# w3 made ternary by one sign and one combined operation, and another order around Wo's tiles

## The diff under test

A w3 strip `v` now gets one sign on ScalarE, `sb = Sign(v + t)` (through the bias), and one VectorE instruction that reads the strip itself: `min(v > t, sb)`, which is 1, 0 or -1. Before, `w3t` held twice that value, so the epsilon of the last layernorm changes from four times eps to eps. The strip buffer is released by the VectorE instruction and no longer by the sign. VectorE, not ScalarE, now waits for the store of the previous w3 strip. In the Wo stage, ScalarE's bias of the residual goes ahead of the eviction of the transposes, one of VectorE's absolute sums goes ahead of the residual addition, the others go ahead of the next tile's third statistic, and ScalarE's absolute sums ahead of its last copy. The thresholds' small matmuls and the signs and additions of the first four strips are placed at other tiles. At the start, V's first tile goes ahead of the transposes of the second tile.

```diff
@@ -462,6 +462,8 @@
                 elif SC.rows[p][0] == "g":
                     who, c = G3_NTH[SC.rows[p][1]]
                     sp.wait_ge(c_g3[who], c)
+                elif SC.rows[p][0] == "w":
+                    sp.wait_ge(c_q, SC.signs[SC.rows[p]])
                 else:
                     sp.wait_ge(c_sgn, SC.signs[SC.rows[p]])
                 sl = SC.slot[n]
@@ -470,7 +472,7 @@
             for i in range(NT):
                 if i == 9:
                     load_strip(0)
-                if i == 14:
+                if i == 13:
                     load_strip(1)
                 load_pieces(("b", i))
             for n in range(2, len(SC.rows)):
@@ -596,7 +598,9 @@
                 mm.then_inc(a_pv, 1)
 
             t1(0)
-            for i in range(NT):
+            v_unit(0)
+            t1(1)
+            for i in range(1, NT):
                 if i + 1 < NT:
                     t1(i + 1)
                 v_unit(i)
@@ -731,6 +735,10 @@
 
             xn2 = xnb
             for i in range(1, NT):
+                if i == 11:
+                    pe.wait_ge(b_xnt, 20)
+                    pe.wait_ge(g_sum, 1)
+                    pe.matmul(bank(5, 0, 1), onesf, gsum[:, 0:1], start=True, stop=True).then_inc(g_mm, 1)
                 if i == 1:
                     pe.wait_ge(t_o, 64)
                     pe.wait_ge(t_m, 64)
@@ -743,10 +751,7 @@
                 if i == 1:
                     pe.wait_ge(t_x, 64)
                     pe.wait_ge(t_st, 60)
-                if i == 10:
-                    pe.wait_ge(b_xnt, 18)
-                    pe.wait_ge(g_sum, 1)
-                    pe.matmul(bank(5, 0, 1), onesf, gsum[:, 0:1], start=True, stop=True).then_inc(g_mm, 1)
+                if i == 11:
                     pe.wait_ge(g_thr, 1)
                 t2(i - 1, (5, 6))
 
@@ -758,12 +763,14 @@
             for k, tb in PLAIN:
                 if (k, tb) == (0, 0):
                     pe.wait_ge(b_xnt, 24)
-                if (k, tb) == (0, 1):
+                if (k, tb) == (0, 0):
+                    pe.wait_ge(b_cp, 60)
+                    sum_mm(4, 1)
+                if (k, tb) == (1, 0):
+                    pe.wait_ge(g_thr, 2)
+                if (k, tb) == (1, 1):
                     pe.wait_ge(b_xnt, 30)
-                    sum_mm(5, 1)
-                if (k, tb) == (1, 1):
                     t2(15, (3, 7))
-                    pe.wait_ge(g_thr, 2)
                 if (k, tb) == (0, 3):
                     pe.wait_ge(b_xnt, 32)
                 if k == 0 and tb < 3:
@@ -1002,31 +1009,30 @@
                     w = 2
                     if k == 0:
                         act.wait_ge(g_thr, 3)
-                    after(act, w_st, 16 * k)
-                    dst = w3t
-                act.activation(dst, src, AF.Sign, bias=thr[:, 2 * w:2 * w + 1],
-                               saturate=False if kind == "w" else None)
+                if kind == "q":
+                    act.activation(dst, src, AF.Sign, bias=thr[:, 2 * w:2 * w + 1])
                 after(act, c_q, c - 1)
-                act.activation(sb, src, AF.Sign, bias=thr[:, 2 * w + 1:2 * w + 2]).then_inc(c_sgn, 1)
+                b = 2 * w + (1 if kind == "q" else 0)
+                act.activation(sb, src, AF.Sign, bias=thr[:, b:b + 1]).then_inc(c_sgn, 1)
 
             for b in range(4):
                 copy_o(0, b)
             use_pieces(("b", 0))
             for i in range(1, NT + 1):
                 rstd_o(i - 1)
+                x_bias(i - 1)
                 if i >= 2:
                     evict2(i - 2)
-                x_bias(i - 1)
+                if i in (12, 14, 16):
+                    signs(("q", (i - 12) // 2))
                 if i < NT:
                     copy_o(i, 0)
                     copy_o(i, 1)
                 rstd_x1(i - 1)
                 if i < NT:
                     copy_o(i, 2)
+                    use_pieces(("b", i))
                     copy_o(i, 3)
-                    use_pieces(("b", i))
-                if i in (12, 15):
-                    signs(("q", i // 15))
 
 
             def sigmoid0(k, tb):
@@ -1066,13 +1072,9 @@
                 act.activation(src, src, AF.Abs, accum_out=gcol[:, 176 + k:177 + k]).then_inc(c_g3[1], 1)
 
             sigmoid0(0, 0)
-            sigmoid0(0, 1)
-            signs(("q", 2))
-            sigmoid0(0, 2)
-            sigmoid0(1, 0)
+            signs(("q", 3))
             evict2(15)
-            signs(("q", 3))
-            for k, tb in PLAIN[4:]:
+            for k, tb in PLAIN[1:]:
                 sigmoid0(k, tb)
             for m in range(1, NPAIR):
                 w3 = Q3_AT.get(m, [])
@@ -1108,7 +1110,7 @@
 
             def rstd_d(t):
                 act.wait_ge(d_st, t + 1)
-                act.activation(lnv[0], mv[0][:, 1:2], AF.Ln, bias=eps_ln4).then_inc(d_ln, 1)
+                act.activation(lnv[0], mv[0][:, 1:2], AF.Ln, bias=eps_ln).then_inc(d_ln, 1)
                 act.wait_ge(d_ln, t + 1)
                 act.activation(rstd[0], lnv[0], AF.Exp, scale=-0.5).then_inc(d_r, 1)
 
@@ -1139,8 +1141,8 @@
             dve.memset(gcol, 0.0)
             dve.memset(onesf, 1.0).then_inc(setup, 1)
 
-            def use_pieces(place):
-                for n in PC.of(place, "D"):
+            def use_pieces(place, lo=0, hi=9):
+                for n in PC.of(place, "D")[lo:hi]:
                     k = PC.rows[n][2]
                     dve.wait_ge(r_ld[PC.slot[n]], 16 * PC.use[n])
                     dve.reduce_sum(gcol[:, k:k + 1], ring[PC.slot[n]], axis=AXL.X,
@@ -1274,25 +1276,33 @@
                 dve.tensor_scalar(xnb[i % 2], ob[i % 2], mv2[:, 0:1], rstd2,
                                   OP.subtract, OP.mult).then_inc(b_xn, 1)
 
+            def add_plain(k):
+                dve.wait_ge(c_sgn, k + 1)
+                dve.tensor_tensor(qop[0][k], qop[0][k], sb, OP.add).then_inc(c_q, 1)
+
             for b in range(3):
                 stat_o(0, b)
             use_pieces(("b", 0))
             for i in range(1, NT + 1):
-                if i == 11:
+                if i == 12:
                     threshold(0, 5, 1)
                 stat_o(i - 1, 3)
                 aggr_o(i - 1)
                 neg_mean(i - 1)
+                if i < NT:
+                    use_pieces(("b", i), 0, 1)
+                else:
+                    threshold(1, 4, 2)
                 x1_tile(i - 1)
                 if i < NT:
                     stat_o(i, 0)
                     stat_o(i, 1)
-                if i == NT:
-                    threshold(1, 5, 2)
                 norm2(i - 1)
+                if i in (12, 14):
+                    add_plain((i - 12) // 2)
                 if i < NT:
+                    use_pieces(("b", i), 1)
                     stat_o(i, 2)
-                    use_pieces(("b", i))
                 if i == 15:
                     dve.wait_ge(r_act, NRA)
                     dve.wait_ge(r_dve, NRD)
@@ -1302,18 +1312,18 @@
                     dve.wait_ge(r_act, PC.cnt[last]["A"])
                     dve.wait_ge(r_dve, PC.cnt[last]["D"])
                     dve.reduce_sum(gsum[:, 0:1], gcol[:, 0:88], axis=AXL.X).then_inc(g_sum, 1)
-                if i in (12, 15):
-                    s = i // 15
-                    dve.wait_ge(c_sgn, s + 1)
-                    dve.tensor_tensor(qop[0][s], qop[0][s], sb, OP.add).then_inc(c_q, 1)
 
 
             def add_signs(row):
                 dve.wait_ge(c_sgn, SC.signs[row])
-                kind, k = row
-                dst = qop[(k // 2) % 2][k % 2] if kind == "q" else w3t
-                dve.tensor_tensor(dst, dst, sb, OP.add,
-                                  saturate=None if kind == "q" else False).then_inc(c_q, 1)
+                dst = qop[(row[1] // 2) % 2][row[1] % 2]
+                dve.tensor_tensor(dst, dst, sb, OP.add).then_inc(c_q, 1)
+
+            def ternary(row):
+                dve.wait_ge(c_sgn, SC.signs[row])
+                after(dve, w_st, 16 * row[1])
+                dve.scalar_tensor_tensor(w3t, cring[SC.slot[SC.n[row]]], thr[:, 4:5], sb,
+                                         OP.is_gt, OP.min, saturate=False).then_inc(c_q, 1)
 
             def s12(m):
                 qa, qb = qop[m % 2]
@@ -1439,7 +1449,7 @@
                     break
                 sum_u2(m, 0)
                 for k in Q3_AT.get(m - 1, [])[1:]:
-                    add_signs(("w", k))
+                    ternary(("w", k))
                 if m + 1 < NPAIR:
                     add_signs(("q", 2 * m + 2))
                 sum_u2(m, 1)
```

## The program it belongs to

```python
def quantize(w):                       # for w1, w2 [5632, 2048] and w3 [2048, 5632]
    gamma = mean(abs(w))
    return clip(round(w / (gamma + 1e-8)), -1, 1)

x = x + layernorm(linear_attention(layernorm(x), Wq, Wk, Wv) @ Wo.T)
h = layernorm(x)
hidden = sigmoid(h @ quantize(w1).T) * (h @ quantize(w2).T)
x = x + layernorm(hidden @ quantize(w3).T)
```

## The kernel as it stood

| what | value |
|---|---|
| time, median of 3 runs | 2575.57 us (2574.86 to 2638.12) |
| time of the profiled execution | 2571.7 us |
| span of the profiled core (slowest of 8) | 2570.2 us (cores 2555.8 to 2570.2) |
| TensorE busy, matmuls | 2389.0 us, 93% of the span |
| VectorE busy | 1432.7 us, 56% |
| ScalarE busy | 1261.4 us, 49% |
| Wo stage and first strips, 521 to 812 us: TensorE busy | 264.07 of 291 us |
| pairs before w3 joins, 812 to 1275 us: TensorE busy | 455.76 of 463 us |
| pairs with w3, 1275 to 1900 us: TensorE busy | 547.22 of 625 us |
| w3 product, 1900 to 2570 us: TensorE busy | 648.80 of 670 us |

### One profiled run, no edit

One profiled execution on the slowest core, in us unless ns is written; L12 is line 12 of the kernel. 1 busy time (PEld: TensorE's weight loads), 2 busy tenths in 40 slices (PEclk: granted clock), 3 DMA queues, 4 the chain that ended last, 5 costly groups with the idle time before them and its releaser, 6 DMA issues.

```text
span 2570.2 us, 33963 instructions; the slowest of 8 cores (2555.8 to 2570.2 us)
## 1 busy us (share of the span) xinstructions
PE 2389.0 (93%) x11246; PEld 1091.4 (42%) x11414; DVE 1432.7 (56%) x1982; ACT 1261.4 (49%) x1495; POOL 99.7 (4%) x159
## 2 busy tenths in 40 slices
PE   4999999999989999999988889888889999999998
PEld 2444444444434444444433333333334444444443
DVE  5678888677667676776666666666652111111111
ACT  4667888755555545555466656666650111111111
POOL 1000000000000000000000000000000000000000
PEclk9999999999989999999999999999999999999999
DMA  7897787688754666665455555555538321232320
GB/s 250 278 298 224 231 242 239 227 276 276 244 184 164 217 226 213 210 232 204 145 180 178 189 179 172 184 196 193 169 136 275 114 103 46 90 111 96 109 66 33
DMA packets 91386, 475.26 MB, mean 185 GB/s; under 512 B 9936, under 2 KB 10064, under 8 KB 57552
## 3 DMA queue, kind: packets, MB, share of 16 engines
q1 hardware_dynamic: 71968, 371.36, 44.1%
q0 software_dynamic: 19248, 101.72, 11.6%
HBM read 404.88 MB, written 68.16 MB: 184 GB/s over the span
## 4 chain that ended last, share of the span: by engine, by line
PE 57%; DVE 15%; issue 10%; ACT 9%; DMA 7%; DVEq 1%; ACTq 0%; POOLq 0%; SPq 0%; POOL 0%
PE psb L833 12%; PE psa L833 11%; PE psa L609 9%; PE psa L826 7%; PE psb L826 7%; DVE arena L1315 4%; ACT arena L1010 4%; PE psa L693 3%; DMA arena<-w3s 2%; PE psb L693 2%; DVE arena L1415 2%; ACT arena L1007 2%; PE psa L594 2%; DVE arena L1374 1%; DVE arena L1150 1%
## 5 line engine op out<-in xcount | busy, mean ns | idle before, releaser
L826 PE MATMUL psa<-arena 128*128 128x512 bf16 x2358 | 554.4, 388 | 72.0 <-DVE arena L1381 68.5
L826 PE MATMUL psb<-arena 128*128 128x512 bf16 x2361 | 543.0, 381 | 15.7 <-ACT arena L1060 9.7
L1150 DVE BATCH_NORM_STATS2 arena<-arena 128x6 f32<-128x512 f32 x256 | 164.7, 682 | 507.5 <-ACT arena L1107 478.6
L826 PEld LDWEIGHTS psa<-arena 128*128 128x128 bf16 x2408 | 236.9, 99 | 369.2 <-issue 99.9
L826 PEld LDWEIGHTS psb<-arena 128*128 128x128 bf16 x2408 | 235.3, 98 | 309.3 <-issue 36.1
L1007 ACT ACTIVATE arena<-arena 128x2048 bf16<-128x2048 f32 (+1 forms) x132 | 264.3, 2002 | 204.4 <-DMA w3f<-arena 204.4
L1315 DVE TENSOR_TENSOR arena<-arena 128x2048 bf16<-128x2048 bf16 (+1 forms) x130 | 205.8, 1583 | 198.8 <-ACT arena L1010 198.8
L833 PE MATMUL psa<-arena 128*128 128x512 fp8e4 x1408 | 307.2, 380 | 4.9 <-DMA arena<-w3f 4.9
L609 PE MATMUL psa<-arena 128*128 128x512 bf16 x1250 | 305.3, 379 | 2.1 <-DVE arena L1195 0.6
L833 PE MATMUL psb<-arena 128*128 128x512 fp8e4 x1408 | 305.2, 379 | 0.0
L1010 ACT ACTIVATE arena<-arena 128x2048 bf16<-128x2048 f32 x132 | 263.1, 1993 | 22.5 <-DVE arena L1315 22.5
(11 more groups left out here) (133 smaller groups left out, 2197.7 us busy)
## 6 DMA issues: line engine op xcount, KB each, us to landing
arena<-w3s SPq DMA_DIRECT2D x88, 1024.0 KB, 6.3
arena<-w1s SPq DMA_DIRECT2D x88, 512.0 KB, 6.3
arena<-w2s SPq DMA_DIRECT2D x88, 512.0 KB, 6.6
arena<-w1s SPq DMA_DIRECT2D x44, 1024.0 KB, 5.8
arena<-w2s SPq DMA_DIRECT2D x44, 1024.0 KB, 5.9
arena<-x POOLq DMA_DIRECT2D x32, 1024.0 KB, 8.8
hids<-arena POOLq DMA_DIRECT2D x44, 512.0 KB, 4.6
arena<-wqk SPq DMA_DIRECT2D x40, 512.0 KB, 5.2
```

Of the source, the lines that this page charges most:

```text
L826: mm = pe.matmul(bank(4 * j + BANKS[prod]), w[:, 128 * d:128 * d + 128], tokens(prod, j, d), start=(d == 0 and prod in (1, 4, 5, 6)), stop ...
L1150: return dve.bn_stats(st_[:, 6 * b:6 * b + 6], src[:, 512 * b:512 * b + 512]).then_inc(s, 1)
```

## Forecast, written ahead of the run

It took TensorE's waits for VectorE in the 22 w3 steps, caused upstream by ScalarE's signs, as hardest hit. 71.5 - 15 + 14 = 70.5 us off 2575.57 gave 2505 us, range 2475 to 2545 us.

## On the chip

Faster: a run takes 0.97% less time than it did.

The changed kernel takes 2549.31 us (median; 2546.83 to 2552.19) beside 2575.22 us for the kernel before on the same chip: a ratio of 0.9903, 95% interval 0.9883 to 0.9922. That is 25.9 us less, where 70.5 us had been forecast. One of the four executions of the kernel before ran in a slower state (2638.12 us), and the ratio leaves it out.

The account below looks back on a forecast made before the run.

Parts of the forecast that it names:

- into its shadow: Wo's tiles, TensorE waiting 17.8 us for the normalised tile: moving the eviction and one absolute sum there was credited 14 us.
- 0.7 us a step, 15 us in all: 22 w3 steps: charge for the second ternary before the first q sum, holding back the next sign, and later strip release.
- The gross gain: 22 first-product steps with w3: nearly all of TensorE's 61.8 + 9.7 = 71.5 us waiting for out22's sum and sigmoids returns.
- The rival: w3 steps: store's wait lands on VectorE ahead of sums, some 3 us each, nothing recovered, 2642 us; slower by over 2% 0.04.

## Looking back

### Why the prediction was wrong

The forecast was 2505 us, within 2475 to 2545 us; the time is 2549.31 us. The direction was right, the size was not: 70.5 us were forecast and 25.9 us came. On the slowest core of the traces the miss is 45.6 us, 70.5 less 2570.2 - 2545.3 = 24.9 us. Of it Wo's stage makes 30.0 us (14 less forecast, 16.0 more measured), the pairs 16.1 us (56.5 forecast, 40.4 measured); the first eight products, which the forecast left out, give 3.8 us back, and the other stages cost 3.3 us.

**The main cause: two waits that the change made or lengthened gave back 98.3 of the 124.2 us that the kernel wins without them.** The changed kernel made VectorE wait for a load in 13 of Wo's tiles, and it kept one sign buffer for w1, w2 and w3, so that ScalarE's signs of w1 and w2 stood until VectorE had read w3's sign. With VectorE's absolute sums put back together the kernel took 2522.8 us, with a sign buffer of its own for w3 2480.4 us, and with both 2454.1 us, beside 2578.3 us for the kernel before in that comparison. The shared buffer is the larger cost: 71.9 us, against 29.5 us for the load. The w3 part of the change alone took 2529.5 us, 0.9816 of the time before, where the whole change took 0.9903.

**The step that failed by its sign: one absolute sum "into its shadow" shortens the chain of Wo's tiles.** The forecast put one of VectorE's sums into the time in which VectorE waits for ScalarE's bias (2.0 us), as 1.2 us of work that fits there. It did not ask when the sum's data lands. The load ahead in the queue waits for a buffer that ScalarE empties late in the tile before, so in the tile looked at the residual addition, behind the sum, started 3.5 us after its bias was there, and VectorE stood 57.2 us in 13 such waits on the slowest core, where it had stood 49.0 us in 14 waits for the bias before. Wo's stage took 284.6 us at the median core instead of 275.3. The Trainium skill, page "PSUM — Partial Sum Buffer", section "Engine vs sequencer instructions", calls VectorE's queue strictly first in, first out; the trace agrees, since the addition had its bias at 568.72 us and started at 572.26 us, behind the waiting sum. The other half of that step held: with the sum back, the eviction behind the bias and the rest of the order bring the stage to 263.2 us, 12.1 us less than before the change, where 14 us had been credited to the whole reordering.

**The term that was mis-sized: 0.7 us a step, 15 us in all, for the second combined operation and the later release of the strip buffers.** Its mechanism was named, the next sign held back by the operation, but its size was read from one idle time of 0.73 us in the old trace. In that trace ScalarE came late for another reason, its wait for the store (204.4 us over the steps with w3), and this hid the wait for the shared buffer `sb` (21.8 us). With the store's wait gone, ScalarE stood 198.0 us for the combined operation instead, and in the step looked at the second sign of a w1 or w2 strip stood 4.77 us. The run with a buffer of its own shows the whole cost: the pairs took 1048.4 instead of 1106.3 us, 57.9 / 22 = 2.6 us a step. That run keeps the later release of the strips, and TensorE's wait for `out22` is 8.4 us in it at most.

**The gross gain was undersized, and hid part of that.** 71.5 us of waits were to come back. From the kernel before to the run without the shared buffer, the pairs lose 1154.3 - 1048.4 = 105.9 us. That is more than the waits, since TensorE's granted clock falls behind the long waits and the matmuls there run slower: on core 1 the steps with w3 had a clock of 0.96 and 228 ns for a matmul in the kernel before, and 1.00 and 216 ns without the waits. Net, 56.5 us were forecast and 48.0 us came at the median core. That these two lie so near is luck: the gain was 34.4 us larger than forecast, and what was owed of it 42.9 us larger.

**What held.** The combined operation takes 2.35 us, about as long as the addition did (2.28 us). The rival, that the store's wait would fall on VectorE ahead of the sums at 3 us a step, did not come about: VectorE waited 11.2 us in 13 waits for stores, from 1300 to 1850 us. The first eight products became 5.0 us shorter at the median core with the signs placed earlier; no run took that part alone. Of the new order at the start nothing is shown: the stages ahead of Wo took 6.3 us more at the median core (2.7 and 3.6 us), but the run with the w3 part alone, which keeps the old start, has 110.9 and 370.2 us there, as the changed kernel has (109.7 and 370.8).

**Left open.** The slowest core lies 21 us above the median core in the changed kernel and 5 us before (medians of the spans 2524.5 and 2565.2 us). With both waits removed it is 6 us. With either one alone removed the slowest and the fastest core still lie 26 to 27 us apart, as in the changed kernel (27.1 us), and why the cores differ was not tried.

### What to carry to other kernels

Before an operation is moved into another's idle time, look up when its input lands and which release its load waits for; an engine that runs in order lends that wait to everything behind it. When a wait is taken away, price the next one on the chain by its program (who reads the shared buffer, and where in that engine's order), not by the idle time that the old trace shows there, since the old wait covers it. A wait of some microseconds on TensorE can cost more than its length, through the lower clock behind it: here waits of 35 to 44 us, by core, went with 57.9 us of time at the median core.

### What the hardware showed that I had not expected

The store of one 256 KB ternary strip took a median of 2.4 us from issue to landing in the kernel before (1290 to 1800 us, slowest core), 6.4 us in the changed kernel and 7.2 us in the kernel with both new waits removed, although each of these kernels is faster than the one named ahead of it. The stores go out at other moments of the step; which transfers they meet there was not tried.
